# A recurrent attention layer, a gated FFN and an expert layer on eight cores: small products gathered in four places of a slot, 32-column tiles for one product, and two product families alternating by fours

**Profiler page.** One profiled execution on the slowest core, in us unless ns is written; L12 is line 12 of the kernel. 1 busy time (PEld: TensorE's weight loads), 2 busy tenths in 40 slices (PEclk: granted clock), 3 DMA queues, 4 the chain that ended last, 5 costly groups with the idle time before them and its releaser, 6 DMA issues.

```text
span 2458.4 us, 46133 instructions; the slowest of 8 cores (2443.5 to 2458.4 us)
## 1 busy us (share of the span) xinstructions
PE 2146.4 (87%) x15712; PEld 1026.0 (42%) x15712; DVE 1250.1 (51%) x2243; ACT 768.7 (31%) x1394; POOL 555.5 (23%) x780
## 2 busy tenths in 40 slices
PE   2479989998989896499999999999999967888987
PEld 0234444443444343244444444444444445743333
DVE  1367877787777765123333333333333245655555
ACT  1345444444444440120202011111111114544444
POOL 4122323232323233000000000000000122344443
PEclk9789999999999998699999999999999978899999
DMA  9811221122111219931010101010100386333443
GB/s 105 104 18 31 42 42 35 40 43 41 36 40 37 45 34 135 163 68 43 11 43 11 43 11 43 11 43 19 35 19 27 68 198 106 58 54 93 93 93 97
DMA packets 98257, 140.18 MB, mean 57 GB/s; under 512 B 10384, under 2 KB 49936, under 8 KB 98032
## 3 DMA queue, kind: packets, MB, share of 16 engines
q0 software_dynamic: 50640, 68.46, 19.2%
q1 hardware_dynamic: 47392, 68.77, 10.3%
HBM read 155.71 MB, written 42.47 MB: 81 GB/s over the span
## 4 chain that ended last, share of the span: by engine, by line
PE 75%; DVE 9%; issue 7%; DMA 6%; ACT 2%; POOL 1%; DVEq 1%; SPq 0%; ACTq 0%; POOLq 0%
PE PK L470 13%; PE PK L500 12%; PE PK L476 12%; PE PK L233 9%; PE PK L251 6%; PE PK L241 4%; PE PK L586 3%; PE PK L544 3%; PE PK L570 3%; DMA XP<-x 3%; PE PK L528 2%; DVE BF L676 2%; DVE AM L720 1%; DMA y<-OU 1%; PE PK L359 1%
## 5 line engine op out<-in xcount | busy, mean ns | idle before, releaser
L862 DVE TENSOR_TENSOR UB<-SL,PK 128x512 bf16<-128x512 bf16 (+1 forms) x176 | 121.0, 687 | 434.9 <-PE PK L476 434.9
L1110 ACT ACTIVATE SL<-PK 128x512 bf16<-128x512 f32 (+1 forms) x176 | 105.1, 597 | 755.7 <-PE PK L470 755.7
L470 PE MATMUL PK<-H,W 128*128 128x512 bf16 (+1 forms) x1408 | 334.6, 381 | 1.7 <-DVE H L821 1.7
L476 PE MATMUL PK<-H,W 128*128 128x512 bf16 (+1 forms) x1408 | 333.2, 379 | 0.0
L500 PE MATMUL PK<-W,UB 128*128 128x512 bf16 x1408 | 306.6, 379 | 0.0
L476 PEld LDWEIGHTS PK<-H,W 128*128 128x128 bf16 (+1 forms) x1408 | 138.3, 98 | 166.5 <-issue 1.3
L500 PEld LDWEIGHTS PK<-W,UB 128*128 128x128 bf16 x1408 | 136.8, 98 | 165.7 <-issue 3.4
L1253 POOL TENSOR_TENSOR QT<-QR,EQ 128x512 bf16<-128x512 bf16 x64 | 73.7, 1152 | 569.4 <-ACT EQ L1047 569.4
L470 PEld LDWEIGHTS PK<-H,W 128*128 128x128 bf16 (+1 forms) x1408 | 134.5, 98 | 158.4 <-issue 9.9
L570 PE MATMUL PK<-F 128*64 128x512 bf16 x1024 | 131.0, 388 | 32.6 <-DVE IB L937 17.0
L233 PE MATMUL PK<-HT,WQ 128*128 128x512 bf16 x512 | 129.8, 399 | 33.0 <-ACT UF L1005 33.0
(11 more groups left out here) (141 smaller groups left out, 3096.3 us busy)
## 6 DMA issues: line engine op xcount, KB each, us to landing
F<-f POOLq DMA_DIRECT2D x8, 2048.0 KB, 20.4
y<-OU SPq DMA_DIRECT2D x32, 512.0 KB, 3.7
W<-w POOLq DMA_DIRECT2D x10, 1024.0 KB, 49.1
XP<-x POOLq DMA_DIRECT2D x34, 256.0 KB, 4.9
x2d<-permreg SPq DMA_DIRECT2D x32, 256.0 KB, 2.0
xsd<-permreg SPq DMA_DIRECT2D x32, 256.0 KB, 2.2
X2L<-x2d SPq DMA_DIRECT2D x32, 256.0 KB, 3.9
XSL<-xsd SPq DMA_DIRECT2D x32, 256.0 KB, 2.9
```

Of the source, the lines that this page charges most:

```text
L470: i = e.matmul(PK[2 * (mc % 2)][0:rows, :], W1[:, kc, mc * 128:mc * 128 + rows], H2[t % 2][:, kc, :], start=(kc == 0), stop=(kc == NKC - 1))
L476: i = e.matmul(PK[2 * (mc % 2) + 1][0:rows, :], W2[:, kc, mc * 128:mc * 128 + rows], H2[t % 2][:, kc, :], start=(kc == 0), stop=(kc == NKC ...
L862: e.tensor_tensor(UB[0:rows, mc, :], SL[k % 2][0:rows, :], PK[2 * (mc % 2) + 1][0:rows, :], ALU.mult).then_inc(S["v_u"], 1)
L1110: e.activation(SL[k % 2][0:rows, :], PK[2 * (mc % 2)][0:rows, :], AF.Silu).then_inc(S["s_silu"], 1)
```

**Old kernel.**

| stretch of the span, us | what runs | TensorE busy | VectorE | ScalarE | GpSimd | granted clock |
|---|---|---|---|---|---|---|
| 545.90 to 573.10 (one slot) | stage A | 25.07 of 27.20 | 20.84 | 12.98 | 8.78 | 0.94 |
| 100 to 800 | stage A | 621.37 of 700 | 522.96 | 334.46 | 218.05 | 0.94 |
| 950 to 1650 | stage B | 652.79 of 700 | 232.71 | 100.57 | 46.38 | 0.96 |
| 2050 to 2120 | sel and f1 | 54.99 of 70 | 39.37 | 34.73 | 21.78 | 0.85 |
| 2120 to 2458 | mostly f2 and scatter | 289.10 of 338 | 192.50 | 157.91 | 142.99 | 0.98 |

**Computes.**

```python
def attention_block(x):                      # x: 16 x 2048 x 1024
    h = rmsnorm(x)
    q, k, v = l2norm(h @ Wq), l2norm(h @ Wk), h @ Wv      # 16 heads of 64
    alpha = sigmoid(h @ Wg)
    S_t = alpha_t * S_{t-1} + k_t (x) v_t;  o_t = S_t^T q_t   # along the sequence
    x = x + o @ Wo
    return x + (silu(h2 @ w1) * (h2 @ w2)) @ w3          # h2 = rmsnorm(x), width 2736

def expert_block(x):                         # groups of 16 tokens, 16 experts of 4 x 64
    logits = x_group @ controller            # per (expert, slot) over the 16 tokens
    perm = one-hot of the largest logit over the group's tokens
    sel = perm^T x_group                     # the token each expert slot takes
    inner = relu(sel @ f1 + bias)
    inter = inner @ f2
    return perm @ inter                      # back to the tokens

y = layernorm(x + attention_block(x));  out = layernorm(y + expert_block(y))
```

**Modification.** In stage A the small products of a slot are gathered in four places (K transposes at the slot's start; update, scores, update; intra, inter, inter and the next K transposes; and the same for the second half of the heads), the two state updates of a half go to two halves of one bank and are added one behind the other on VectorE, with three state buffers for two; the sums of squares stand one bank of products later, and the orders of VectorE and ScalarE follow. In stage C the f2 products use four tiles of 32 columns, each a single product over the 128 rows, where two tiles of 64 columns took two accumulated products each; there are as many products as before. Of the 16 PSUM copies of a pair, ScalarE takes 12 (10 before) and VectorE 4 (6 before); two f2 blocks follow each scatter bank; masks have three buffers for two and copies sixteen for twelve. Selections and f1 pairs alternate by fours, with three PSUM buffers for selections; VectorE adds the bias of f1 in one 128x512 operation in place of eight of 128x64 on two engines, and the relu moves to GpSimd's build of BD.

```diff
-IBR = 12
+IBR = 16
+SELA, SELV = 160, 96
+SELVN = (1, 2, 3, 3, 4, 5, 6, 6)
+SELAN = (1, 2, 3, 5, 6, 7, 8, 10)
 ...
-    SS = [[sbt("SS%d%d" % (g, i), [128, 4, 64], BF16) for i in range(2)] for g in range(2)]
+    SS = [[sbt("SS%d%d" % (g, i), [128, 4, 64], BF16) for i in range(3)] for g in range(2)]
 ...
-    BD = [F1c1[:, i * 2048:(i + 1) * 2048].rearrange("p (j c) -> p j c", c=64) for i in range(2)]
-    PX = [F1c1[:, 4096 + i * 2048:4096 + (i + 1) * 2048].rearrange("p (b t) -> p b t", t=256) for i in range(2)]
-
-    ACN = (0, 1, 3, 4, 5, 6, 8, 9, 10)
-    DVN = (0, 1, 1, 2, 3, 4, 4, 5, 6)
+    BD = [F1c1[:, i * 1024:(i + 1) * 1024].rearrange("p (j c) -> p j c", c=32) for i in range(2)]
+    PX = [F1c1[:, 2048 + i * 2048:2048 + (i + 1) * 2048].rearrange("p (b t) -> p b t", t=256) for i in range(3)]
 ...
             def upd(g, c):
-                u = (2 * m + g) * 2 + c
                 if c == 0:
                     e.wait_ge(S["v_kT"], 2 * m + g + 1)
-                    e.wait_ge(S["s_v"], 2 * (4 * mt + mj) + 2)
-                if u > 0:
-                    e.wait_ge(S["v_t"], u)
+                    e.wait_ge(S["s_v"], 2 * m + 2)
+                    if 2 * m + g > 0:
+                        e.wait_ge(S["v_t"], 2 * (2 * m + g))
+                else:
+                    e.wait_ge(S["p_U0"], 2 * m + g + 1)
                 for a in range(4):
                     h = 4 * g + a
                     for hh in range(2):
-                        i = e.matmul(PU[hs(hh), a * 64:(a + 1) * 64],
+                        i = e.matmul(PU[hs(hh), c * 256 + a * 64:c * 256 + (a + 1) * 64],
                                      KX[g][hs(c), a * 128 + hh * 64:a * 128 + (hh + 1) * 64],
                                      VT[mt % 2][hs(c), mj, h * 128 + hh * 64:h * 128 + (hh + 1) * 64],
                                      start=True, stop=True)
-                i.then_inc(S["p_U"], 1)
+                i.then_inc(S["p_U" if c else "p_U0"], 1)
 ...
+            if gl:
+                ktr(0)
             if pj:
                 if s > 0:
                     e.wait_ge(S["s_k"], 2 * s)
                 if w > 0:
                     e.wait_ge(S["v_x2"], 2 * w)
                 fproj(P0, WG, "wg", 2 * j, "p_g")
-            if gl:
-                ktr(0)
-            if pj:
                 if s > 0:
                     e.wait_ge(S["s_v"], 2 * s)
                 fproj(P1, WG, "wg", 2 * j + 1, "p_g")
             if gl:
+                upd(0, 0)
                 scores(0)
+                upd(0, 1)
             if pj:
                 e.wait_ge(S["s_u"], 2 * s + 1)
                 fproj(P0, WQ, "wq", 2 * j, "p_q")
-            if gl:
-                upd(0, 0)
-            if pj:
                 e.wait_ge(S["s_u"], 2 * s + 2)
                 fproj(P1, WK, "wk", 2 * j, "p_k")
-            if gl:
-                intra(0)
-                inter(0, 0)
-
-            def ssq(h):
-                e.wait_ge(S["v_sq"], h + 1)
-                if h > 0:
-                    e.wait_ge(S["s_lk"], h)
-                e.matmul(PSS[:, :], CN["bdm"][:, :], SQ[:, :], start=True, stop=True).then_inc(S["p_ssq"], 1)
-
-            def ssk(h):
-                e.wait_ge(S["v_sk"], h + 1)
-                e.wait_ge(S["s_lq"], h + 1)
-                e.matmul(PSS[:, :], CN["bdm"][:, :], SK[:, :], start=True, stop=True).then_inc(S["p_ssk"], 1)
-
-            if pj:
-                ssq(2 * s)
             if wo:
                 if pj:
                     e.wait_ge(S["s_q"], 2 * s + 1)
 ...
                     e.wait_ge(S["v_x2"], 2 * w)
                 wout(P0, 0)
             if gl:
-                upd(0, 1)
-            if pj:
-                ssk(2 * s)
-                e.wait_ge(S["s_k"], 2 * s + 1)
-                fproj(P1, WQ, "wq", 2 * j + 1, "p_q")
-            if gl:
+                intra(0)
+                inter(0, 0)
                 inter(0, 1)
                 ktr(1)
             if pj:
+                ssq(2 * s)
+                e.wait_ge(S["s_k"], 2 * s + 1)
+                fproj(P1, WQ, "wq", 2 * j + 1, "p_q")
+                ssk(2 * s)
                 if wo:
                     e.wait_ge(S["v_x2"], 2 * w + 1)
                 else:
                     e.wait_ge(S["s_q"], 2 * s + 1)
                 fproj(P0, WK, "wk", 2 * j + 1, "p_k")
             if gl:
+                upd(1, 0)
                 scores(1)
+                upd(1, 1)
             if pj:
-                ssq(2 * s + 1)
                 e.wait_ge(S["s_q"], 2 * s + 2)
                 vproj(P1, 0)
-            if gl:
-                upd(1, 0)
-            if pj:
-                ssk(2 * s + 1)
+                ssq(2 * s + 1)
+            if s + 4 < NS:
+                if gl:
+                    e.wait_ge(S["v_kT"], 2 * m + 2)
+                xtr(s + 4)
             if wo:
                 if pj:
                     e.wait_ge(S["s_k"], 2 * s + 2)
                 else:
                     e.wait_ge(S["v_x2"], 2 * w + 1)
                 wout(P0, 1)
+            if pj:
+                ssk(2 * s + 1)
             if gl:
                 intra(1)
                 inter(1, 0)
+                inter(1, 1)
             if pj:
                 e.wait_ge(S["s_v"], 2 * s + 1)
                 vproj(P1, 1)
-            if gl:
-                upd(1, 1)
-                inter(1, 1)
-            if s + 4 < NS:
-                if gl:
-                    e.wait_ge(S["v_kT"], 2 * m + 2)
-                xtr(s + 4)
 ...
+        def select(it, a):
+            n = it * 8 + a
+            tt = (it % 4) * 8 + a
+            e.wait_ge(S["g_P"], n + 1)
+            if n >= 3:
+                e.wait_ge(S["v_sel"], 6 * ((n - 3) // 8) + SELVN[(n - 3) % 8])
+                e.wait_ge(S["s_sel"], 10 * ((n - 3) // 8) + SELAN[(n - 3) % 8])
+            for kc in range(NKC):
+                i = e.matmul(PK[(0, 2, 6)[n % 3] + kc // 4][:, (kc % 4) * 128:(kc % 4 + 1) * 128],
+                             YR[:, tt, kc * 128:(kc + 1) * 128],
+                             PB[n % 4][:, :, :].rearrange("p e g -> p (e g)"),
+                             start=True, stop=True)
+            i.then_inc(S["p_sel"], 1)
+
         for it in range(16):
-            blk, h4 = it // 4, it % 4
-            for a in range(8):
-                n = it * 8 + a
-                tt = h4 * 8 + a
-                e.wait_ge(S["g_P"], n + 1)
-                if n >= 2:
-                    e.wait_ge(S["v_sel"], n - 1)
-                    e.wait_ge(S["s_sel"], n - 1)
-                for kc in range(NKC):
-                    i = e.matmul(PK[2 * (n % 2) + kc // 4][:, (kc % 4) * 128:(kc % 4 + 1) * 128],
-                                 YR[:, tt, kc * 128:(kc + 1) * 128],
-                                 PB[n % 2][:, :, :].rearrange("p e g -> p (e g)"),
-                                 start=True, stop=True)
-                i.then_inc(S["p_sel"], 1)
+            for hb in range(2):
+                for a in range(4 * hb, 4 * hb + 4):
+                    select(it, a)
                 if it > 0:
-                    f1pair(it - 1, a)
-        for a in range(8):
-            f1pair(15, a)
+                    for pr in range(4 * hb, 4 * hb + 4):
+                        f1pair(it - 1, pr)
+        for pr in range(8):
+            f1pair(15, pr)
 ...
-                for x in range(2):
-                    for c in range(2):
-                        m = 2 * b + c
-                        i = e.matmul(PK[2 * (b % 2) + half][hs(c), :], BD[p % 2][:, 2 * m + x, :],
-                                     F2v[b // 2][:, (2 * m + x) % 8, half * 512:(half + 1) * 512],
-                                     start=(x == 0), stop=(x == 1))
+                for q in range(4):
+                    i = e.matmul(PK[2 * (b % 2) + half][q * 32:(q + 1) * 32, :], BD[p % 2][:, 4 * b + q, :],
+                                 F2v[b // 2][:, (4 * b + q) % 8, half * 512:(half + 1) * 512],
+                                 start=True, stop=True)
             i.then_inc(S["p_f2"], 1)
 ...
-                if a == 0 and half == 0 and b in (0, 5, 6, 7):
-                    n = 5 if b == 0 else b + 1
-                    e.wait_ge(S["s_ib"], 10 * p + ACN[n])
-                    e.wait_ge(S["v_ib"], 6 * p + DVN[n])
-                i = e.matmul(PK[6 + half][:, :], PX[p % 2][:, b, a * 128:(a + 1) * 128],
+                if a == 0 and half == 0 and b % 2 == 0:
+                    e.wait_ge(S["s_ib"], 12 * p + 3 * (b // 2) + 1)
+                elif a == 0 and half == 0:
+                    e.wait_ge(S["s_ib"], 12 * p + 3 * (b // 2) + 2)
+                elif a == 0 and b == 0:
+                    e.wait_ge(S["s_ib"], 12 * p + 12)
+                    e.wait_ge(S["v_ib"], 4 * p + 4)
+                i = e.matmul(PK[6 + half][:, :], PX[p % 3][:, b, a * 128:(a + 1) * 128],
                              IB[(p * 8 + b) % IBR][:, half * 512:(half + 1) * 512],
                              start=(b == 0), stop=(b == 7))
```

(204 more changed lines are left out.)

93 lines of the change are left out of this document (34 added, 59 removed).

**Effect.** The edit saved 3.9% of the run time.

The changed kernel takes 2366.76 us (median of four, 2362.84 to 2396.47) against 2457.64 us before, 91 us less; the ratio is 0.9612 (95% interval 0.9582 to 0.9642). The forecast was 2293 us, a gain of 165. Some executions show a lower granted clock on one die and take longer, so every ratio here is of the others alone, and with the old attention stage, where such executions move the median, the time is told by the ratio.

A forecast was written before the change was run, and what follows sets the result against it. TensorE was taken to set the time in all three stages; savings of 80 + 10 (attention), 60 (expert products) and 15 (selections and f1) sum to 165 us, giving 2293 us, range 2250 to 2350.

The forecast's parts named there:

- Expert products: a pair from 16.7 to 13 us: Stage C, f2 products: faster products and fewer copy waits save 3.7 us in each of 16 pairs, 60 us.
- The step on TensorE: Stage C: f2 products four at a time take half, 3.5 us less a pair; TensorE alone comes to 11.5 us.
- the term for the output buffers: Stage C: two buffers go round sum, statistics, normalisation and a 4 us write in two blocks' time; pair taken as 13 us.
- most of the wait for the squares of q goes, and with it the slow stretch behind it: Stage A: most of 1.7 us wait and 1.5 us slow products goes, 2.7 us in some 30 slots, 80 us.
- 10 us for fewer shapes: Stage A: fewer changes between tile shapes and the transposes put earlier add perhaps 10 us.
- the sum of squares stands 2 us later: Stage A: the sum moves behind the eight output products, about 2 us later; VectorE gets one more state pair before the squares.
- VectorE, busy 20.8 us a slot, stays just below: Stage A: VectorE's busy time of 20.8 us a slot stays just below what sets the slot, TensorE.
- Selections and f1: 1 us a round, 15 us: Selections and f1: a 7.9 us round loses perhaps 1 us to switching between shapes; saving it brings 15 us in all.
- The strongest way to the other side: Stage A: state updates ahead of VectorE's scan cost TensorE over 3 us in 32 slots, 2480 us; slower overall given 0.03.

**Why the prediction was wrong in size and right in direction.**

The forecast was 2293 us, a range of 2250 to 2350; the measured time is 2366.8 us against 2457.6 before, 91 us saved of 165 forecast. Faster was right, the size was not. The main cause of the gain is the new order of the attention stage: with that stage's old orders put back alone the kernel took about 2428 us (ratio 0.9878 to the kernel before), so they bring some 61 us of the 91. The main cause of the shortfall is the f2 stage (f2 and scatter products, 277 us before), bound by the round of its two output buffers: 20 us came where 60 were forecast, and without the mask loads that slow the output writes the kernel took 2318.0 us. The attention stage brought 60 of 90.

- **Expert products: a pair from 16.7 to 13 us, 60 us in all.** Wrong, by 40 us; this is the largest miss. The step on TensorE held in the main: sixteen f2 products take 0.98 us instead of 1.92, and TensorE's busy time in a pair at full clock fell from 15.2 to about 12.0 us. The failed step is the term for the output buffers. The forecast named them, but sized their round with "a write of some 4 us". In the changed kernel the writes in the chain of waits take 8.6 to 9.2 us, single ones up to 12.9. A round is sums and statistics 4.0, GpSimd 1.6, normalisation 1.3 and the write, 15.7 to 16.5 us together. The median of all writes had hardly moved (3.7 us before, 4.2 after); what counts is the write of the odd block, for SyncE issues eight mask loads of 64 KB ahead of it. The trace of before already showed it: behind the loads four odd writes took 5.6, 5.6, 6.6 and 6.7 us, the even ones between them 2.8 to 3.8 (2200 to 2260 us). There the write came 4.4 us after the last load was issued, now it comes 1.6 us after. With those loads left out every write landed in 2.6 to 4.8 us, a pair took 12.3 us and the stage 215 us instead of 256, close to the 217 forecast. With three output buffers and the loads in place the stage took 225 us. With each f2 product made twice it took 260 us: TensorE had room for nearly all of the doubled work. On each transfer engine, descriptors of one queue are consumed in ring order, says the Trainium skill, DMA: Bandwidth & Descriptors, section "Queues, rings and completion order"; writes of 2.7 us without the loads ahead and of 8.6 to 9.2 us behind them agree with it. Whether the loads' place in the queue or their share of the memory's throughput costs more was not separated.

- **Attention: most of the wait for the squares of q goes, and with it the slow stretch behind it, 80 us, and 10 us for fewer shapes.** Half right. (VectorE squares q and k, and TensorE waits for the squares to sum them.) The waits for the squares of q did not go: 50.4 us before, 48.0 after. The slow stretch (eight products in 3.4 to 3.6 us instead of 1.89) became rarer, in 7 of 24 slots where it was in 15 of 22, and the granted clock over 200 to 850 us rose from 0.96 to 0.98 of 2.4 GHz (core 2). Such a stretch was also worth less than the 1.5 us forecast: a slot with it took 27.1 to 27.5 us against 26.1 without it before (slots with the same two waits only), and 26.0 against 25.0 after, for without it part of the time comes back as a wait for the squares of k. On the mean of the slots from 200 to 800 us (27.20 us before, 25.44 after) TensorE's work at full clock fell by 0.8 us (23.6 to 22.8), the slow stretches took 0.6 us less and the waits 0.3 us less (2.5 to 2.2). That is 42 us in the 23 slots that hold both projections and recurrence. Another 15 us came in the first slots, which have no recurrence yet: two of them took 17.3 us each, where they took 21.3 and 21.9, with fewer waits and no slow stretch. So the work, put at "perhaps 10 us", was the largest single piece in the full slots, and the waits the smallest.

- **Attention: the sum of squares stands 2 us later, while VectorE has only one more pair of state operations in front of it, and VectorE, busy 20.8 us a slot, stays just below.** This is the step that failed in the attention stage. TensorE's row ahead of that sum grew by 1.9 us, as said. But VectorE's row, from its min of the first gate bank to the squares of q, grew by 1.3 us, from 7.5 to 8.8: the pair of state operations brought 1.05 us, and the min of the second gate bank, moved ahead of the mask, waits 0.6 us for its exponential. So the wait fell by 0.4 us only, from 2.0 to 1.6. And VectorE was counted by its sum, where what binds is a ring through three engines: from the last squares of k 7.0 us of TensorE to the second gate bank, 0.7 us for the exponential on ScalarE, and from there 17.3 us of VectorE's row, with 0.9 us of gaps in it, until the last squares again, 25.0 us together. With the second state update of the first half moved behind the first squares, still inside the ring, a plain slot fell by 0.2 us and the stage by 11 us, and the wait moved from the squares of q (47.8 to 13.6 us) to those of k (17 to 34 us). With the second half's update put behind the last squares too, out of the ring, the slot fell by another 1.07 us, an update's length; the stage took 876 us, 43 less than in the changed kernel, and the kernel 2332.1 us, with no less work on VectorE.

- **Selections and f1: 1 us a round, 15 us.** Right: 171.8 to 158.0 us, a round of 7.9 us now takes 6.8. Which piece of the change did it (fewer switches of shape, a third buffer, the bias in one operation) was not tested.

- **The strongest way to the other side: TensorE waits over 3 us more a slot, 2480 us.** It did not come, though VectorE's row, which it named, is part of what binds. The two state updates ahead of the scan cost a part of the gain, not more than that.

**What to carry to other kernels.**

Where an engine's wait is to be hidden by putting work ahead of it, follow the ring once round all engines back to the same instruction; here a state update moved within the ring gave 0.2 us a slot, and one moved past the ring's last member gave its full 1.07 us. When a faster engine shortens a period, take the duration of a transfer from the one that stands behind other transfers in its queue, not from the median, and count how many buffers its round may span. A doubled product that costs almost nothing is a cheap proof that the engine no longer sets the stage; read the granted clock beside it, for the doubled work can raise it, as it did here.

**What the runs showed of the hardware.**

- GpSimd's long product holds VectorE up in the middle of the ring. VectorE's min over 128x512 takes 0.41 us while GpSimd has only small work (the kernel before) and 1.64 us beside GpSimd's long product (the changed kernel). VectorE's timeline before, VectorE's after and GpSimd's after:

```profile
469.87 0.41 DVE L669 TENSOR_SCALAR UF<-UF 128x512 f32<-128x512 f32 x1
```

```profile
487.19 1.64 DVE L664 TENSOR_SCALAR UF<-UF 128x512 f32<-128x512 f32 x1 [0.63 <-ACT UF L989]
...
504.11 0.42 DVE L701 TENSOR_TENSOR SK<-KR 128x512 bf16<-128x512 bf16 x1
```

```profile
486.23 2.31 POOL L1236 TENSOR_TENSOR permreg<-permreg,permtm 128x1024 bf16<-128x1024 bf16 x1
```

  The min starts at 487.19 and ends at 488.83, just behind the end of GpSimd's product at 488.54. The Trainium skill, SBUF — State Buffer, section "SBUF: two separate sides", says that the port pair these two engines share is held exclusively for a whole instruction by whichever starts first, where VectorE's operation runs in a two-port mode or has two SBUF inputs. The trace agrees, in that the min ends only when the product has. By the two durations some 1.2 us of each slot's ring goes there, an estimate; no run took the product away. The kernel before had the same collision (a min of 2.01 us at 466.74).

- GpSimd takes 1.50 us for a max over 64x512 (bf16), where before it built the same tile half by two copies of 64x256 in 0.40 us each: 9.16 us of GpSimd a pair instead of 7.61. No run shows what that costs.

- Four column tiles of 32 really run side by side: sixteen products of 512 columns take 0.98 us, with two tiles of 64 they took 1.92 us.

- TensorE's granted clock follows its waits in the f2 stage. It was 1.00 before, 0.89 to 0.93 in the changed kernel, where TensorE stands for the output buffers in each pair, and 1.00 again without the mask loads (2113 to 2300 us, cores 1, 2 and 5). So a wait can cost again in the products behind it, as in the attention stage.
